# The last sweep's addition of x1 moved from GpSimd to VectorE, in a graph network of three sweeps

## The diff under test

VectorE executes the addition for every chunk of the last sweep. It stands in VectorE's program behind the eighth slab of the next chunk's first block. GpSimd keeps the stores and waits for one semaphore, `out_ready`, for every chunk.

```diff
 @block.gpsimd
-            def add_x1(c):
-                pool.wait_ge(h_ready, c - CHUNKS + 1)
-                if chunks[c][1] < FETCHED:
-                    pool.wait_ge(x1_back[chunks[c][1]], 16)
-                nc.gpsimd.tensor_tensor(h_bufs[c % 2][:], h_bufs[c % 2][:], x1_place(c), ALU.add
-                                        ).then_inc(out_ready, 1)
...
             for c in range(2 * CHUNKS, len(chunks)):
-                if c < len(chunks) - 1:
-                    add_x1(c)
-                    pool.wait_ge(out_ready, c - 2 * CHUNKS + 1)
-                else:
-                    pool.wait_ge(last_out_ready, 1)
+                pool.wait_ge(out_ready, c - 2 * CHUNKS + 1)
                 pool.dma_start(out_t[chunks[c][1]], h_bufs[c % 2][:]).then_inc(out_stored[c % 2], 16)
 @block.vector
-            def last_result():
-                c = len(chunks) - 1
+            def add_x1(c):
                 dve.wait_ge(h_ready, c - CHUNKS + 1)
-                dve.wait_ge(x1_back[chunks[c][1]], 16)
+                if chunks[c][1] < FETCHED:
+                    dve.wait_ge(x1_back[chunks[c][1]], 16)
                 nc.vector.tensor_tensor(h_bufs[c % 2][:], h_bufs[c % 2][:], x1_place(c), ALU.add
-                                        ).then_inc(last_out_ready, 1)
+                                        ).then_inc(out_ready, 1)
...
+                    if c > 2 * CHUNKS and slab == 7:
+                        add_x1(c - 1)
...
             finish_sum(len(chunks) - 1)
-            last_result()
+            add_x1(len(chunks) - 1)
```

More of the change, by code:

```diff
@@ L267, in build @@
         out_ready = sem("out_ready")
-        last_out_ready = sem("last_out_ready")
         out_stored = [sem(f"out_stored{p}") for p in range(2)]
```

## The program it belongs to

```python
# x: 8192 x 128, adj: 8192 x 8192, all float32
h = relu(layernorm(x))
x = x + (h @ W_self.T + (adj @ h) @ W_neigh.T + b)        # the result is called x1
h = relu(layernorm(x))
g = relu(adj @ (h @ W1) + b1)
g = relu(adj @ (g @ W2) + b2)
return x + g                                              # x1 is added here
```

## The kernel as it stood

| what | value |
|---|---|
| median of three runs | 2234.63 us (2234.13 to 2235.6) |
| span of the profiled execution | 2231.1 us |
| TensorE busy (PE) | 2196.2 us, 98% |
| VectorE busy (DVE) | 1642.9 us, 74% |
| ScalarE busy (ACT) | 1409.9 us, 63% |
| GpSimd busy (POOL) | 40.7 us, 2% |
| DMA | 600.10 MB, mean 269 GB/s |

### One profiled run, no edit

The page is one execution under the profiler, slowest core; times in us unless marked ns, Lnnn a source line. Parts: engine busy times, 40 slices in busy tenths (PEclk is TensorE's granted clock), DMA queues, the critical chain, the costliest instruction groups (busy, mean ns, idle before and its releaser), DMA issues.

```text
span 2231.1 us, 27668 instructions
## 1 busy us (share of the span) xinstructions
PE 2196.2 (98%) x9932; PEld 1806.4 (81%) x9932; DVE 1642.9 (74%) x1594; ACT 1409.9 (63%) x1510; POOL 40.7 (2%) x56
## 2 busy tenths in 40 slices
PE   7999999999999999999999999999999999999997
PEld 5788888888888888888888888888888888888875
DVE  7887887776766565666786868686777768677697
ACT  7877766675655554555675757575666656556575
POOL 1000000000000000000000000000000000000012
PEclk9999999999999999999999999999999999999999
DMA  8887877676766565666776767676777767778795
GB/s 330 314 329 297 335 298 297 250 304 238 271 224 258 209 251 188 225 226 236 278 294 247 272 257 274 253 282 245 264 262 266 267 240 295 263 278 306 289 346 198
DMA packets 86032, 600.10 MB, mean 269 GB/s; under 512 B 9920, under 2 KB 10432, under 8 KB 15296
## 3 DMA queue, kind: packets, MB, share of 16 engines
q1 hardware_dynamic: 80480, 577.02, 69.5%
q0 software_dynamic: 5472, 22.02, 2.6%
HBM read 590.61 MB, written 8.39 MB: 268 GB/s over the span
## 4 chain that ended last, share of the span: by engine, by line
PE 93%; ACT 2%; DVE 2%; DMA 1%; issue 1%; POOL 0%; ACTq 0%; DVEq 0%
PE lead_acc L806 49%; PE side_acc L806 27%; PE work_ps L806 13%; DVE a_rest L616 1%; PE work_ps L765 1%; DMA a_ring<-in_adj_t 1%; ACT a_high L472 1%; PE work_ps L750 1%; PE work_ps L758 1%; ACT part L436 1%; PE side_acc L765 0%; PE lead_acc L740 0%; DVE stats L566 0%; PE work_ps L723 0%; ACT squares L501 0%
## 5 line engine op out<-in xcount | busy, mean ns | idle before, releaser
L616 DVE TENSOR_TENSOR a_rest<-a_ring,a_high 128x1024 fp32r<-128x1024 f32 x1096 | 1325.3, 1231 | 543.9 <-ACT a_high L472 533.1
L472 ACT ACTIVATE a_high<-a_ring 128x1024 fp32r<-128x1024 f32 x1096 | 1150.8, 1058 | 783.9 <-PE side_acc L806 662.0
L806 PE MATMUL lead_acc<-a_high,g_high 128*128 128x512 f32 x1744 | 550.6, 397 | 11.5 <-DVE a_rest L616 9.2
L806 PE MATMUL lead_acc<-a_rest,g_high 128*128 128x512 f32 x1744 | 537.7, 389 | 0.0
L806 PE MATMUL lead_acc<-a_high,g_rest 128*128 128x512 f32 x1744 | 537.3, 389 | 0.0
L806 PEld LDWEIGHTS lead_acc<-a_high,g_high 128*128 128x128 f32 x1744 | 321.3, 188 | 85.0 <-DVE a_rest L616 14.9
L806 PEld LDWEIGHTS lead_acc<-a_rest,g_high 128*128 128x128 f32 x1744 | 327.4, 188 | 69.0
L806 PEld LDWEIGHTS lead_acc<-a_high,g_rest 128*128 128x128 f32 x1744 | 327.4, 188 | 68.8
L806 PE MATMUL side_acc<-a_high,g_high 128*128 128x512 f32 x896 | 276.4, 390 | 0.0
L806 PE MATMUL side_acc<-a_rest,g_high 128*128 128x512 f32 x896 | 275.9, 389 | 0.0
L806 PE MATMUL side_acc<-a_high,g_rest 128*128 128x512 f32 x896 | 275.9, 389 | 0.0
(11 more groups left out here) (70 smaller groups left out, 472.4 us busy)
## 6 DMA issues: line engine op xcount, KB each, us to landing
a_ring<-in_adj_t SPq DMA_DIRECT2D x548, 1024.0 KB, 4.9
x_t<-x_buf POOLq DMA_DIRECT2D x8, 512.0 KB, 6.5
g_all<-in_adj_t POOLq DMA_DIRECT2D x4, 1024.0 KB, 5.7
g_all<-in_x_t POOLq DMA_DIRECT2D x7, 512.0 KB, 7.6
g_all<-x_t POOLq DMA_DIRECT2D x6, 512.0 KB, 3.6
part<-in_x_rows POOLq DMA_DIRECT2D x5, 512.0 KB, 6.8
out_t<-h_buf POOLq DMA_DIRECT2D x4, 512.0 KB, 3.8
out_t<-squares POOLq DMA_DIRECT2D x4, 512.0 KB, 3.7
```

The costliest lines, as they stand in the source:

```text
L472: nc.scalar.activation(a_high[:, u % DEPTH], slab_of(blk, u), ACT.Copy).then_inc(high_ready, 1)
L616: rest = nc.vector.tensor_tensor(a_rest[:, u % DEPTH], slab_of(blk, u), a_high[:, u % DEPTH].bitcast(F32), ALU.subtract)
L806: mm = nc.tensor.matmul(acc[:, cols(half)], w[:, g, u], a[:, u % DEPTH, cols(half)], start=blk.kind == EXTRA and u == 0 and (w, a) == (g_h ...
```

## Expected

The prediction took VectorE, stretched by GpSimd's additions, to pace the last sweep, with loads also limiting some blocks. Savings of 2 + 0.6 + 0.4 + 1.4 = 4.4 us gave 2230.2 us, range 2228.5 to 2232.9 us.

## Timing with the edit

The edit hardly moved the run time (-0.29%).

The changed kernel takes 2227.68 us (median of 11 runs, 2225.04 to 2230.26), the kernel before beside it 2234.13 us (11 runs, 2231.99 to 2235.6). The ratio is 0.9971, with a 95% interval of 0.9962 to 0.9980: 6.45 us less. The profiled execution after the change took 2230.26 us, the slowest of its eleven, and its span is 2228.3 us.

A forecast was written before the change was run, and what follows sets the result against it.

The forecast's parts named there:

- held: Last sweep's blocks around 2140 to 2170 us: also held by loads, at most about 4% can return, 0.6 us for two.
- paced: Last sweep, where VectorE alone sets the pace: blocks fall to 11.4 us, 1.0 us saved each, 2 us for two.
- the block before the last: Last sweep's next-to-last block: the limit by the loads halves the gain there, to 0.4 us.
- the last block: End of last sweep: final subtraction loses its stretching, new addition fits into the wait for six matmuls, 1.4 us saved.
- The loads limit the rest: Last sweep outside VectorE's own pace: DMA share 0.96 caps gains, 0.6 us around 2140 to 2170 us, 0.4 us later.
- The rival: Loads pace nearly every block, six new additions of 1.13 us delay the ring: about 2240 us; slower by over 0.2%: 0.03.

## Review

### Why the direction was right and the size too small

The main cause is that GpSimd's additions held up VectorE, which paces the last sweep. It is shown by running all four combinations on one chip. With only GpSimd adding x1 to the first seven chunks the kernel took 2233.76 us, with only VectorE 2227.60 us, with both (GpSimd's result unused) 2236.47 us, with neither 2224.39 us. So GpSimd's seven additions cost 9.4 us without VectorE's (2233.76 - 2224.39) and 8.9 us beside them, though GpSimd is busy for 2% of the span; VectorE's cost 3.2 and 2.7 us. (With both, the profile shows TensorE's granted clock at 0.50 in two places of the last sweep, which by estimate made some 3 us of that execution; with only the one or the other, or neither, it is 1.00 there.) The change trades the one for the other: -9.4 + 3.2 = -6.2 us. The same change, measured twice, brought 6.45 and 6.16 us.

How an addition on one engine is paid on another is seen in single instructions. The tile `a_rest` in the kernel before, VectorE's subtractions of the last sweep, min/median/max in ns, then first and last start and shape:

```profile
L616 DVE TENSOR_TENSOR a_rest<-a_ring,a_high x41: 1206/1211/3284, 2139.5 to 2216.2; 128x1024 fp32r<-128x1024 f32 x41
L616 DVE TENSOR_TENSOR a_rest<-g_all,a_high x8: 1207/1211/3281, 2168.0 to 2177.3; 128x1024 fp32r<-128x1024 f32 x8
```

And the same in the changed kernel:

```profile
L575 DVE TENSOR_TENSOR a_rest<-a_ring,a_high x43: 1211/1217/1227, 2138.4 to 2214.8; 128x1024 fp32r<-128x1024 f32 x43
L575 DVE TENSOR_TENSOR a_rest<-g_all,a_high x8: 1214/1217/1219, 2170.3 to 2179.4; 128x1024 fp32r<-128x1024 f32 x8
```

With GpSimd adding, one subtraction lasts up to 3284 ns; without, none over 1227 ns. Each of GpSimd's seven additions lengthens one subtraction, by 1.35 to 2.07 us, which is more than the 1.13 us by which VectorE is delayed when it makes the addition itself. All seven lengthened subtractions lie on the chain of work that ended last. The Trainium skill, page "SBUF — State Buffer", section "Who interferes with whom", states that a VectorE instruction with two SBUF inputs contends with a GpSimd instruction that reads SBUF, and that the ports they share are an exclusive lock. The trace agrees: only subtractions, which have two SBUF inputs, are lengthened, and beside each of the 28 GpSimd additions in five profiles the lengthened one ends 1.08 or 1.09 us after the addition does. VectorE's sum, which takes one input from TensorE's accumulator, ran beside the end of an addition in the run with both and took its usual 1.22 us.

Point by point, what was predicted:

The stages of the last sweep are named here by what was forecast for them: "held" are the blocks of its second to fourth chunk, beside which the DMA engines are 0.95 to 0.96 busy, "paced" the next three, up to the block before the last.

- VectorE's own work for a block plus its stretching by GpSimd makes the 12.43 us between blocks, and without GpSimd it is 11.4 us, 1.0 us less. Right: 11.35 us, 1.08 us less in each paced block.
- In the last block all of the stretching of the last subtraction, 1.4 us, is saved, since VectorE's new addition hides behind TensorE's last six matmuls. Right: the last subtraction fell from 2.58 to 1.23 us, and the last block from 10.69 us (10.57 us in a second execution) to 8.93 and 9.33 us, 1.2 to 1.8 us.
- The loads limit the rest: with a DMA share of 0.96 at most about 4% can come back, so 0.6 us in the held blocks, and only half, 0.4 us, in the block before the last. This is the step that failed: the loads did not limit the gain in that way, and both terms were too small. (The 0.6 us were counted for two blocks, where there are three, and are half of 4% of two slices of 15 us.) The block before the last gained its full 1.08 us. The three held blocks, which took 38.27, 38.26 and 38.94 us in three executions with GpSimd's additions beside them, took 38.65, 36.64 and 35.86 us in three with VectorE's, 1.4 us less on average though nothing in the first, and 34.58 us with neither. The busy share was not a measure of what the loads could still give: with no additions the two windows from 2140 to 2170 us show 394 and 398 GB/s where the kernel before has 360 and 364 GB/s at 0.96 and 0.95. SyncE refills a ring tile only when VectorE's subtractions of it are done, so a lengthened subtraction also delays the next load. The chain that ended last shows this in the held blocks of the kernel before (start us, length us, what ran):

```profile
2139.47 2.84 DVE a_rest L616
...
2142.33 6.46 DMA a_ring<-in_adj_t
...
2148.81 1.06 ACT a_high L472
...
2151.90 2.85 DVE a_rest L616
...
2154.77 7.68 DMA a_ring<-in_adj_t
```

The subtractions of 2.84 and 2.85 us, lengthened by GpSimd, each end just before the load that ScalarE's next copy waits for. So the loads and the stretching were not two limits side by side of which the longer counts: the stretched subtraction stands in front of the load, on one path. How much of the held blocks' time it makes was not tried by itself.

By the traces the sum is 3.25 us in the three paced blocks (2.4 us were counted), 1.4 to 1.8 us in the last block (1.4 counted), and -0.4 to 2.4 us in the held ones (0.6 counted): 4.6 us in the first profiled execution and 6.2 us in the second, against 4.4 us predicted. That the first comes so near to 4.4 us is luck: its held blocks lost 0.4 us instead of gaining 0.6 us, and it was the slowest of its eleven. So the measured 2227.68 us lies 0.8 us below the range, which began at 2228.5 us.

The rival, that the loads set the pace of nearly every block and the new additions make it slower (about 2240 us), did not come about. Loads do matter once VectorE is quicker: the held blocks, the same within 0.01 us in two executions of the kernel before, spread over 2.8 us in three executions with VectorE's additions. In the longest of these, the first profiled one, two loads on the chain took 8.87 and 8.97 us from the release of their tile, where the chain before has 6.46 and 7.68 us; what makes a load land later in one execution than in another was not tried.

### What to carry to other kernels

An engine that is 2% busy can still be the costliest in a stretch: look for instructions of the pacing engine that are longer than their median, and for what ran beside them. Moving work to an idle engine is a gain only if the two don't hold each other up; here the addition cost more on the idle engine than on the busy one. And a DMA share close to one need not say that the rate has reached its limit (here 360 GB/s at 0.96 became 394 at 1.00); what a stage's loads allow is better seen in a run with the other work taken out.

### What the runs showed that was not expected

GpSimd's wait can be long. In the run in which GpSimd added beside VectorE, for nobody, the same 128x1024 addition takes 2.40 us at its shortest (2.38 us in the kernel before), and 10.27 us where it begins in a stretch in which VectorE's instructions follow each other without a gap; nothing of VectorE's was lengthened there until the addition's last 1.2 us (2188.82 to 2190.04 us). In the kernel before GpSimd is let in after one or two instructions, and here only after some eight. Mostly VectorE had paused: for 24 of the 28 additions of the five profiles that have them, the subtraction that is lengthened stands behind a gap of VectorE's of 0.06 us or more (where the profile names what it waited for, ScalarE's copy), and the one of 10.27 us got in while VectorE's sum ran, which reads TensorE's accumulator. For the other three there is no such gap, so what decides stays open, and no run tried it. Spans on GpSimd are rough, so the start of the lengthened subtractions is the safer mark.

The Trainium skill, page "GPSIMD Engine Reference", section "8. Key points", calls VectorE about twice as fast for elementwise work. The trace agrees: 2.38 us at the shortest against 1.22 us for the same addition.

The start moves by up to 1.8 us from one execution to the next (first products at 23.90 to 25.71 us), with the same instructions. A single pair of profiled spans would have put the gain at 2.8 us where eleven runs of each say 6.45 us.
